# Attention values on TensorE: the low part of the last 64 weight rows as 64-row tiles, two tiles of a chunk at a time

### What does this kernel compute?

```python
x = x + xattn(layernorm(x), ctx_768, ...)
# in xattn: 4096 context rows, 64 prompt rows and 256 image rows, 192 features each
ctx = concatenate([context, prompt @ w_prompt, x @ w_img])   # 4416 x 192
k = ctx @ w_k                                                # 192 x 512
v = ctx @ w_v                                                # 192 x 512, 8 heads of 64
out = softmax(q @ k.T * SCALE) @ v
```

### What was edited?

In every chunk but the last, the last 64 features stand as before in half of the columns, and turned (left part in rows 0 to 63, rounded part in rows 64 to 127) in the other half. The product of `cr` with `wvrl` takes the rounded rows only: a 64-row matmul for each tile, issued for one tile of the chunk's first pair and one of its second, which use different row halves. These four come last in a chunk, after the other sixteen matmuls of its four tiles. The DMA, ACT, DVE and POOL steps that fill `raw` and `cr` are split in two for the two halves of the columns.

```diff
+def rest_parts(c):
+    first, second = slice(0, REST), slice(REST, P)
+    if c == NCH - 1:
+        return ((0, keys_of(c), first, second),)
+    return ((0, CHUNK // 2, second, first), (CHUNK // 2, CHUNK, first, second))
...
             def context_in(i):
                 a, b = RAW[i]
-                for part in range(2):
-                    rows = P if part == 0 else REST
-                    sp.dma_start(raw[0:rows, a:b, part, :], ...).then_inc(raw_in[i], 16)
+                sp.dma_start(raw[:, a:b, 0, :], ...).then_inc(raw_in[i], 16)
+                for lo, hi, rows, other in rest_parts(a):
+                    sp.dma_start(raw[rows, a:b, 1, lo:hi], ...).then_inc(raw_in[i], 16)
...
-            sp.wait_ge(raw_in[0], 32)
+            sp.wait_ge(raw_in[0], 48)
...
-                pool.tensor_tensor(cr[REST:P, cols], raw[0:REST, c, 1, :], cr[0:REST, cols].bitcast(F32),
-                                   ALU.subtract).then_inc(crlo, 1)
+                for lo, hi, rows, other in rest_parts(c):
+                    part = slice(c * CHUNK + lo, c * CHUNK + hi)
+                    ins = pool.tensor_tensor(cr[other, part], raw[rows, c, 1, lo:hi], cr[rows, part].bitcast(F32), ALU.subtract)
+                ins.then_inc(crlo, 1)
...
-                act.activation(cr[0:REST, cols], rest, ACT.Copy).then_inc(chi, 1)
+                parts = rest_parts(c)
+                for lo, hi, rows, other in parts:
+                    rest = raw[rows, c, 1, lo:hi] if c < NCH - 1 else DEN[rows, lo:hi]
+                    ins = act.activation(cr[rows, c * CHUNK + lo:c * CHUNK + hi], rest, ACT.Copy)
+                ins.then_inc(chi, 1)
...
-            def values(half, g):
-                a, b = VG[g]
-                ps = bank_free("values", half, g)
+            def values(half, c):
                 cols = slice(half * 4 * XD, (half + 1) * 4 * XD)
-                for jt in range(a, b):
-                    r = rows_of(jt)
-                    keys = slice(jt * P, jt * P + r)
-                    o = ps[0:r, (jt - a) * 256:(jt - a) * 256 + 256]
-                    terms = ((c1h, wv1h), (c1h, wv1l), (c1l, wv1h), (cr, wvrh), (cr, wvrl))
-                    for t, (s, w) in enumerate(terms):
-                        ins = mm(o, s[:, keys], w[:, cols], start=(t == 0), stop=(t == len(terms) - 1))
-                ins.then_inc(vp_done, 1)
+                pair = groups_of(c)
+                whole = len(rest_parts(c)) == 1
+                for g in pair:
+                    a, b = VG[g]
+                    ps = bank_free("values", half, g)
+                    terms = ((c1h, wv1h), (c1h, wv1l), (c1l, wv1h), (cr, wvrh), (cr, wvrl))[:5 if whole else 4]
+                    for jt in range(a, b):
+                        r = rows_of(jt)
+                        keys = slice(jt * P, jt * P + r)
+                        o = ps[0:r, (jt - a) * 256:(jt - a) * 256 + 256]
+                        for t, (s, w) in enumerate(terms):
+                            ins = mm(o, s[:, keys], w[:, cols], start=(t == 0 and (whole or jt == a)), stop=(t == 4))
+                    if whole:
+                        ins.then_inc(vp_done, 1)
+                if not whole:
+                    for n in range(2):
+                        for g, (lo, hi, rows, other) in zip(pair, rest_parts(c)):
+                            jt = VG[g][0] + n
+                            ins = mm(bank_at["values", half, g][:, n * 256:n * 256 + 256], cr[rows, jt * P:(jt + 1) * P], wvrl[rows, cols],
+                                     start=False, stop=(n == 1))
+                            if n == 1:
+                                ins.then_inc(vp_done, 1)
```

More of the change, by code:

```diff
@@ L83, in new_values, with groups_of @@
     c = p * NCH + g - NCH - 2
-    return (2 * c, 2 * c + 1) if 0 <= c < NCH else ()
+    return c if 0 <= c < NCH else None
+def groups_of(c):
+    return (2 * c, 2 * c + 1)
+def rest_parts(c):
[3 more added lines that the diff above has]
+    return ((0, CHUNK // 2, second, first), (CHUNK // 2, CHUNK, first, second))
 def next_chunk(g):
@@ L376, in perceiver @@
                     takes(("keys", p + 1, next_chunk(g)), klo, place(p + 1, next_chunk(g)) + 1)
-                for i in new_values(p, g):
+                for i in (groups_of(new_values(p, g)) if new_values(p, g) is not None else ()):
                     takes(("values", 1, i), vp_out, len(VG) + i + 1)
@@ L461, in context_in @@
                 a, b = RAW[i]
-                for part in range(2):
-                    rows = P if part == 0 else REST
-                    sp.dma_start(raw[0:rows, a:b, part, :],
-                                 ctxT[part * P:part * P + rows, a * CHUNK:b * CHUNK].rearrange(
-                                     "p (c k) -> p c k", k=CHUNK)).then_inc(raw_in[i], 16)
+                sp.dma_start(raw[:, a:b, 0, :],
+                             ctxT[0:P, a * CHUNK:b * CHUNK].rearrange("p (c k) -> p c k", k=CHUNK)).then_inc(raw_in[i], 16)
+                for lo, hi, rows, other in rest_parts(a):
+                    sp.dma_start(raw[rows, a:b, 1, lo:hi],
+                                 ctxT[P:D_CTX, a * CHUNK:b * CHUNK].rearrange("p (c k) -> p c k", k=CHUNK)[:, :, lo:hi]).then_inc(raw_in[i], 16)
             sp.dma_start(wraw[:, 0:2, :], w_k).then_inc(kw_in, 16)
@@ L618, in context_hi @@
                 if c < NCH - 1:
-                    act.wait_ge(raw_in[[a <= c < b for a, b in RAW].index(True)], 32)
-                    first, rest = raw[:, c, 0, :], raw[0:REST, c, 1, :]
+                    act.wait_ge(raw_in[[a <= c < b for a, b in RAW].index(True)], 48)
+                    first = raw[:, c, 0, :]
                 else:
                     act.wait_ge(xc_done, 1)
-                    first, rest = PV[:, 0:keys_of(c)], DEN[0:REST, 0:keys_of(c)]
+                    first = PV[:, 0:keys_of(c)]
                 act.activation(c1h[:, cols], first, ACT.Copy).then_inc(chi, 1)
-                act.activation(cr[0:REST, cols], rest, ACT.Copy).then_inc(chi, 1)
+                parts = rest_parts(c)
[3 more added lines that the diff above has]
+                ins.then_inc(chi, 1)
             weights_hi(0)
@@ L722, in _ @@
                         sums_out(p - 1)
-                    for i in new_values(p, g):
-                        values_out(1, i)
+                    if new_values(p, g) is not None:
+                        for i in groups_of(new_values(p, g)):
+                            values_out(1, i)
                     exp_unit(u)
@@ L869, in context_lo @@
                 dve.wait_ge(chi, 2 * c + 2)
-                rest = raw[0:REST, c, 1, :] if c < NCH - 1 else DEN[0:REST, 0:w]
-                dve.tensor_tensor(cr[REST:P, cols], rest, cr[0:REST, cols].bitcast(F32), ALU.subtract).then_inc(crlo_v, 1)
+                for lo, hi, rows, other in rest_parts(c):
+                    part = slice(c * CHUNK + lo, c * CHUNK + hi)
+                    rest = raw[rows, c, 1, lo:hi] if c < NCH - 1 else DEN[rows, lo:hi]
+                    ins = dve.tensor_tensor(cr[other, part], rest, cr[rows, part].bitcast(F32), ALU.subtract)
+                ins.then_inc(crlo_v, 1)
                 if c == NCH - 1:
@@ L1294, in _ @@
                     pe.wait_ge(wlo, 4)
-                values(0, 2 * c)
-                values(0, 2 * c + 1)
+                values(0, c)
                 if c == 0:
@@ L1392, in _ @@
                         keys(p + 1, next_chunk(g))
-                    for i in new_values(p, g):
-                        values(1, i)
+                    if new_values(p, g) is not None:
+                        values(1, new_values(p, g))
                     scores(u)
```

### What does the profiler show before the change?

The page is one execution under the profiler, slowest core; times in us unless marked ns, Lnnn a source line. Parts: engine busy times, 40 slices in busy tenths (PEclk is TensorE's granted clock), DMA queues, the critical chain, the costliest instruction groups (busy, mean ns, idle before and its releaser), DMA issues.

```text
span 428.5 us, 9077 instructions
## 1 busy us (share of the span) xinstructions
PE 414.9 (97%) x3601; PEld 338.1 (79%) x3601; DVE 323.4 (75%) x598; ACT 239.5 (56%) x452; POOL 175.8 (41%) x103
## 2 busy tenths in 40 slices
PE   8899999999999999999999899999899999999997
PEld 7788766666677887877666666677689999999997
DVE  4678628888967869758999667548459899998883
ACT  4766365444555454453445666535557857777650
POOL 1465004888665665726888678804100000000000
PEclk9999999999999999999999999999999999999999
DMA  7992000000000000001000000399202636660000
GB/s 239 233 282 68 0 2 2 2 1 2 2 2 2 0 2 2 0 12 41 2 0 2 2 2 2 108 315 370 88 2 68 215 137 210 210 208 2 2 2 25
DMA packets 18345, 30.63 MB, mean 71 GB/s; under 512 B 2368, under 2 KB 13888, under 8 KB 18304
## 3 DMA queue, kind: packets, MB, share of 16 engines
q1 hardware_dynamic: 18176, 29.79, 21.9%
q0 software_dynamic: 128, 0.26, 0.3%
HBM read 29.79 MB, written 0.26 MB: 70 GB/s over the span
## 4 chain that ended last, share of the span: by engine, by line
PE 88%; DVE 4%; DMA 3%; ACT 2%; issue 1%; POOL 1%; SPq 1%; DVEq 0%; POOLq 0%
PE bank L1342 14%; PE bank L1327 12%; PE bank L1236 10%; PE bank L1225 9%; PE bank L1570 6%; PE bank L1575 6%; PE bank L1571 6%; PE bank L1246 5%; DMA raw<-ctxT 3%; PE bank L1593 3%; PE bank L1592 3%; PE bank L1595 3%; PE bank L1434 2%; DVE ering L934 1%; PE bank L1540 1%
## 5 line engine op out<-in xcount | busy, mean ns | idle before, releaser
L890 DVE TENSOR_REDUCE mx<-bank 128x1 f32<-128x512 f32 (+1 forms) x144 | 87.6, 659 | 22.2 <-PE bank L1246 22.0
L934 DVE TENSOR_TENSOR ering<-bank,mb 128x512 f32<-128x512 f32 (+1 forms) x128 | 79.4, 664 | 23.3 <-PE bank L1327 18.6
L696 ACT ACTIVATE ering<-ering 128x512 f32<-128x512 f32 (+1 forms) x128 | 74.2, 614 | 26.3 <-DVE ering L934 26.1
L561 POOL TENSOR_TENSOR esum<-esum,ering 128x1024 f32<-128x1024 f32 (+1 forms) x32 | 74.4, 2325 | 15.5 <-ACT ering L696 12.5
L561 POOL TENSOR_TENSOR esum_odd<-esum_odd,ering 128x1024 f32<-128x1024 f32 (+1 forms) x26 | 61.0, 2345 | 28.0 <-ACT ering L696 26.6
L1342 PE MATMUL bank<-ering,v 128*64 128x256 f32 (+1 forms) x560 | 69.0, 386 | 2.0 <-ACT pvs L710 2.0
L1327 PE MATMUL bank<-qh,ks 64*128 64x256 f32 (+1 forms) x560 | 64.3, 289 | 0.9 <-DVE ering L934 0.8
L649 ACT ACTIVATE ks<-bank 128x512 fp32r<-128x512 f32 (+1 forms) x36 | 20.9, 580 | 71.6 <-PE bank L1236 71.6
L1342 PEld LDWEIGHTS bank<-ering,v 128*64 128x64 f32 (+1 forms) x560 | 37.3, 136 | 25.0 <-issue 5.1
L1327 PEld LDWEIGHTS bank<-qh,ks 64*128 64x128 f32 (+1 forms) x560 | 48.2, 184 | 10.4 <-issue 7.9
L1570 PE MATMUL bank<-xh,gu_l 128*128 128x256 f32 x180 | 47.2, 284 | 0.0
(11 more groups left out here) (216 smaller groups left out, 885.2 us busy)
## 6 DMA issues: line engine op xcount, KB each, us to landing
wgu<-exp_wgu SPq DMA_DIRECT2D x8, 1408.0 KB, 6.1
wd<-exp_wd SPq DMA_DIRECT2D x8, 640.0 KB, 7.4
wdt_s<-wdT SPq DMA_DIRECT2D x3, 1024.0 KB, 10.8
raw<-ctxT SPq DMA_DIRECT2D x3, 512.0 KB, 7.7
wgu<-base_wgu SPq DMA_DIRECT2D x1, 1408.0 KB, 6.1
raw<-ctxT SPq DMA_DIRECT2D x5, 256.0 KB, 7.7
wd<-exp_wd SPq DMA_DIRECT2D x16, 64.0 KB, 7.5
wd<-base_wd SPq DMA_DIRECT2D x1, 640.0 KB, 9.4
```

The costliest lines, as they stand in the source:

```text
L561: pool.tensor_tensor(acc_e, acc_e, ering[n % RING][0:r, :, part, :], ALU.add).then_inc(summed, 1)
L696: act.activation(e, e, ACT.Exp, scale=XD ** -0.5).then_inc(e_ready, 1)
L890: dve.tensor_reduce(mx[:, k, c:c + 1], bank_at["look", p, c, k][:, 0:keys_of(c)], AX_X, ALU.max).then_inc(pr_max, 1)
L934: dve.tensor_tensor(ering[u % RING][0:r, h, 0:n, :], bank_at["scores", u, h][0:r, 0:n * T].rearrange("p (n t) -> p n t", n=n), top_of, ALU ...
```

### How fast was the old version?

| | |
|---|---|
| time, median of 3 runs | 430.29 us (430.02 to 430.48) |
| the profiled execution's own time | 430.56 us |
| its span in the profile | 428.5 us |
| PE busy | 414.9 us (97%) |
| DVE busy | 323.4 us (75%) |
| ACT busy | 239.5 us (56%) |
| POOL busy | 175.8 us (41%) |
| PE's share of the chain that ended last | 88% |
| values' matmuls (L1225) in that chain | 9% |
| one DMA issue on SyncE's queue, opening | 0.60 us |

### What happened to the run time?

About level: a run takes 0.43% less time than it did.

| | before | after |
|---|---|---|
| time, median of 7 runs | 430.29 us | 427.91 us (427.39 to 428.65) |
| ratio to before, 95% interval | | 0.9957 (0.9945 to 0.9969) |
| profiled execution's own time | 430.56 us | 428.54 us |
| its span | 428.5 us | 426.5 us |
| PE busy | 414.9 us | 411.5 us |

The kernel became faster by 0.43%, or some 2 us. To find where, compare when a chunk's keys start, the first work of each chunk. The timeline of the kernel before, at the end of the opening (first row), and in the second head pair: the first chunk with values of the second half, the next two, and the chunk after the last of the eight.

What follows compares the result with a forecast made beforehand. TensorE was taken to bound the kernel where the change acts. From 430.3 us, 1.9 us came off for the second half and 0.1 us for the opening, giving 428.3 us; range 427.2 to 429.6.

Steps and rivals of the forecast that it cites:

- in the second half of the values TensorE is the bound: Values of the second half: TensorE busy 57.77 of 58 us; 0.24 us saved a chunk, eight chunks, 1.9 us.
- The switch between row sizes only moves: Values to scores or looks: the step from 128 rows to 64 exists already and only moves, so no added cost.
- The opening's net: Opening chunks: later data at chunk 2 set against savings in chunks 2 to 7, counted as 0.1 us of gain.
- later data at chunk 2: Opening, chunk 2: extra DMAs (0.60 us each to issue) and split GpSimd subtraction (0.2 us longer) cost 0.4 to 1.4 us.
- 1.0 us saved behind it: Opening, chunks 2 to 7: at most 6 x 0.24 = 1.4 us saved, by estimate 1.0 us.
- the late copy of the first bank of values: Opening: ScalarE copies the first value bank later, so the next chunk's keys may wait some 0.1 us for it.
- Neighbours in pairs: Low matmuls of a full chunk: two pairs on the two row halves, each pair advancing by 0.12 us.

### Why was the prediction right?

The forecast was 428.3 us, in a range of 427.2 to 429.6, with 0.78 on faster; the kernel took 427.91 us, 0.9957 (0.9945 to 0.9969) of before.

**The main cause: in the second half of the values TensorE is the bound, and the low matmuls, now on both row halves, hold it for less time.** TensorE was busy 57.77 of 58 us there. A chunk's four matmuls for the low weights, each of 64 rows now, were forecast to take two steps of 0.12 us less than the four of 128 rows: 0.24 us a chunk for eight chunks, 1.9 us. Measured: a chunk fell from 7.91 to 7.67 us, the eight together from 63.80 to 61.95 us, 1.85 us. Two runs show that the rows are the cause. With all four low matmuls of a chunk on one row half, their number, size and order unchanged, a chunk took 7.90 us, the eight 63.82 us and the kernel 429.86 us, 0.9991 (0.9977 to 1.0005) of before. With the new layout of the context but five 128-row matmuls a tile, the eight took 63.82 us too and the kernel 429.55 us, 0.9992 (0.9976 to 1.0009) of before.

**The switch between row sizes only moves: right.** The prediction gave the step from 128 rows to 64 no cost of its own, since the scores had made it before. The four low matmuls take 0.34 us, since the first pair behind 128-row work takes 0.22 us (0.34 less a step of 0.12); the first score pair had taken 0.22 us before and now takes 0.12. Where an experiment added two switches to each opening chunk, by putting the pairs ahead of the 128-row matmuls, a chunk took 4.58 us instead of 4.52 though a wait of 0.31 us had gone: nearly 0.2 us a switch. The Trainium skill's "TensorEngine Tiling (Array Packing)", Tiling Modes (Key Properties), says that changing the tiling mode drains TensorE; the trace agrees in that a switch costs time, but doesn't show what happens in it.

**The opening's net, 0.1 us forecast: right within its size, by two errors that cancelled, which is luck.** The forecast set 0.4 to 1.4 us of later data at chunk 2 against 1.0 us saved behind it. Measured, the keys of chunk 2 started at 21.19 instead of 21.14 us, and from there to the keys behind the opening it took 41.12 instead of 41.16 us: both terms came to almost nothing. The two kernels leave the opening level, at 62.30 and 62.31 us. One execution of each can't settle tenths here: the first keys of all started between 11.18 and 12.25 us in the six kernels with the new layout, whose work is the same up to there.
- The prediction had that point come 0.4 to 1.4 us later, for the extra DMAs and the split subtraction. GpSimd's two halves did take 0.24 us more (1.52 against 1.28 us), and the last DMA issue for chunk 2 did end later, at 11.93 instead of 10.56 us. But the context landed sooner after its issue, in a median of 5.1 us instead of 7.3; ScalarE took up chunk 2 at 16.91 instead of 17.66 us, without the wait of 1.31 us, and TensorE's wait of 0.34 us for GpSimd was gone. Counting the extra DMA issues as lateness was the step that failed: issue and landing are different things. Why landing is quicker was not tried; every run with the new layout had it (medians of 5.1 to 5.7 us).
- The prediction gave chunks 2 to 7 about 1.0 us of gain, with 0.1 us lost in each to the late copy of the first bank of values. That wait was the right one, but 0.31 us long, seven times, 2.2 us: more than the 0.24 us a chunk that the pairs save. An opening chunk grew from 4.41 to 4.52 us. Only chunk 6, which other TensorE work follows before the next keys, had no wait behind it; it took 6.89 us with pairs and 7.17 without. With the pairs left out of the opening alone, the other chunks took 4.42 us with no such wait, and the kernel 427.91 us, so the pairs in the opening gave nothing that can be measured.

**Neighbours in pairs: a detail that didn't matter.** The change issues the low matmuls in pairs, side by side on different row halves, and the prediction counted one step of 0.12 us for each such pair. With the four in an order where only the middle two were neighbours on different row halves, the four still took 0.34 us and the kernel 428.19 us, 0.9963 (0.9951 to 0.9976) of before.

### What carries over to other kernels?

Where TensorE is the bound and a contraction uses half of its rows, put equal numbers of such matmuls on both row halves, next to other 64-row work: here the gain was one step of 256 columns (0.12 us) for each pair, and one more switch of row size cost nearly two such steps (about 0.2 us). Before counting a saving on TensorE, look at which copy frees the bank that its next matmul takes: finishing two banks together at the end of a stage gave the opening's saving back here, as seven waits of 0.31 us. Price a split DMA by when its data land, not by the number of its issues.

### What did the runs show of the hardware that I had not expected?

- One row half of TensorE can run ahead of the other. With all four low matmuls of a chunk on one half, a score matmul started at 134.95 us, ahead of two low matmuls that stand before it in the program (135.06 and 135.18 us). That this score uses the other half is inferred, since the trace doesn't name the half; the order of the four, which cost nothing when it was changed (0.34 us either way), fits it. The Trainium skill's "TensorE: Matmul & The Clock Gate", Part 3 (The mechanism), says that matmuls start and end in strict program order; this trace differs in the starts, and the measurement decides; ends are not measured in it.
- The DMAs of the context landed in a median of 5.1 us instead of 7.3, though there are fifteen instead of ten. The splitting isn't shown to be the cause, and the sizes differ; but the three loads of 512 KB, which stayed whole, also took 5.6 us instead of 7.7.
